# Projections in a row without waits on TensorE, a recurrence whose first round is a product made beforehand, and heads on four row tiles

**Profile.** One profiled execution on the slowest core, in us unless ns is written; L12 is line 12 of the kernel. 1 busy time (PEld: TensorE's weight loads), 2 busy tenths in 40 slices (PEclk: granted clock), 3 DMA queues, 4 the chain that ended last, 5 costly groups with the idle time before them and its releaser, 6 DMA issues.

```text
span 193.0 us, 5300 instructions; the slowest of 8 cores (192.1 to 193.0 us)
## 1 busy us (share of the span) xinstructions
PE 171.6 (89%) x1889; PEld 121.4 (63%) x1889; DVE 147.8 (77%) x647; ACT 140.4 (73%) x509; POOL 17.0 (9%) x44
## 2 busy tenths in 40 slices
PE   6989898879998989999999897889999999979980
PEld 2567675456676756677666675467589768546750
DVE  0397997789997989999879977989650599569532
ACT  3169996169999998897999943388579589249930
POOL 8100011100111011000000132200200000100011
PEclk9999999999999999999999999999999999999997
DMA  5999999999900000000000000000000000000001
GB/s 81 242 321 259 254 286 324 326 343 329 297 31 5 0 2 3 0 3 0 3 3 3 0 3 0 2 3 0 0 3 2 3 0 0 5 0 0 3 0 25
DMA packets 3630, 15.29 MB, mean 79 GB/s; under 512 B 656, under 2 KB 2192, under 8 KB 2704
## 3 DMA queue, kind: packets, MB, share of 16 engines
q1 hardware_dynamic: 3600, 14.90, 26.2%
HBM read 14.83 MB, written 0.07 MB: 77 GB/s over the span
## 4 chain that ended last, share of the span: by engine, by line
PE 50%; ACT 28%; DVE 11%; issue 8%; POOL 2%; POOLq 0%; DVEq 0%
ACT probs L1357 20%; PE turned L1041 11%; PE scores L1006 9%; PE mixed L1061 6%; PE chain_ps L1084 6%; ACT probs_t L1369 5%; PE turned L942 4%; DVE probs L1454 3%; PE scores L1084 3%; PE scores L1240 2%; PE turned L1242 2%; PE scores L958 2%; POOL rstd L932 1%; DVE stats L1481 1%; DVE probs_t L1466 1%
## 5 line engine op out<-in xcount | busy, mean ns | idle before, releaser
L1357 ACT ACTIVATE probs<-probs,minus_max 128x256 f32<-128x256 f32 (+1 forms) x176 | 85.4, 489 | 16.7 <-DVE minus_max L1454 16.7
L1041 PE MATMUL turned<-ident_in,probs 128*128 128x128 f32 x336 | 49.6, 280 | 3.8 <-ACT probs L1357 2.6
L1041 PEld LDWEIGHTS turned<-ident_in,probs 128*128 128x128 f32 x336 | 36.5, 141 | 14.6 <-ACT probs L1357 4.7
L1357 ACT ACTIVATION_READ_ACCUMULATOR probs<-probs,minus_max 128x1 f32 x176 | 33.6, 191 | 0.0
L1369 ACT ACTIVATE probs_t<-turned 128x512 f32<-128x512 f32 (+1 forms) x47 | 26.0, 570 | 3.6 <-PE turned L1041 3.6
L1466 DVE COPY probs_t<-turned 128x512 f32<-128x512 f32 (+1 forms) x41 | 26.5, 659 | 0.8 <-PE turned L1041 0.6
L932 POOL TENSOR_TENSOR rstd<-moments,minus_half 128x1 f32<-128x1 f32 x21 | 11.5, 549 | 159.8 <-DVE moments L1485 159.8
L1454 DVE CUSTOM_DVE_ANT_0 probs<-scores,bias 128x256 f32<-128x256 f32 x64 | 23.4, 420 | 2.3 <-PE scores L1006 2.0
L942 PE MATMUL turned<-filler 128*128 128x384 bf16 x80 | 19.7, 353 | 1.2 <-POOL filler L906 1.2
L1454 DVE CUSTOM_DVE_ANT_0 probs<-scores,zeros 128x256 f32<-128x256 f32 x48 | 17.5, 418 | 0.7 <-PE scores L1021 0.5
L1454 DVE DVE_READ_ACCUMULATOR2_ANT minus_max<- 128x1 f32 x176 | 14.6, 83 | 0.0
(11 more groups left out here) (239 smaller groups left out, 266.7 us busy)
## 6 DMA issues: line engine op xcount, KB each, us to landing
bias<-in_bias SPq DMA_DIRECT2D x4, 2048.0 KB, 32.0
w_l<-in_w_l SPq DMA_DIRECT2D x2, 1024.0 KB, 15.1
rows<-in_rows SPq DMA_DIRECT2D x1, 1024.0 KB, 16.0
rows<-in_rows SPq DMA_DIRECT2D x1, 704.0 KB, 11.8
rows<-in_rows SPq DMA_DIRECT2D x1, 448.0 KB, 7.1
w_l<-in_w_l SPq DMA_DIRECT2D x1, 384.0 KB, 13.6
w_l<-in_early SPq DMA_DIRECT2D x1, 320.0 KB, 5.6
w_l<-in_early SPq DMA_DIRECT2D x1, 192.0 KB, 4.7
```

Source lines behind the costliest of these rows:

```text
L1041: last = pe.transpose(turned[:, half, q * S + c * P:q * S + (c + 1) * P], probs[gi % 2][:, 2 * half + q, c * P:(c + 1) * P], ident[:, :])
L1357: last = act.activation(out, out, ACT.Exp, bias=minus_max_of(a, s, m, slice(pos, pos + 1)), scale=-1.0, accum_out=sums[s][:, head(a, m, po ...
```

**Timings so far.**

| | before |
|---|---|
| time, median of 3 runs | 194.86 us |
| the profiled execution | 194.81 us |
| its span on the slowest core (spans of all eight 192.1 to 193.0) | 193.0 us |
| TensorE busy | 171.6 us (89%) |
| VectorE busy | 147.8 us (77%) |
| ScalarE busy | 140.4 us (73%) |
| mean granted TensorE clock, by core | 0.994 to 1.000 |
| chain of waits, by engine | TensorE 50%, ScalarE 28%, VectorE 11%, issue 8% |

**Computes.**

```python
q, k, v = heads(q_in, Wq, bq), heads(kv_in, Wk, bk), heads(kv_in, Wv, bv)   # projections
scores = jnp.einsum('bhqd,bhkd->bhqk', q, k) * (1.0 / np.sqrt(HD))
attn = jax.nn.softmax(scores, axis=-1)
...
# layer 2
U = (xn @ W_in.T + b_in) @ Bmat

def step(s, u_t):
    s = jax.nn.silu(s @ A.T) + u_t
    return (s, s)
_, states = jax.lax.scan(step, jnp.zeros((builder_state.shape[0], S), U.dtype), U.transpose(1, 0, 2))
ssm_out = jnp.einsum('tbs,sh->bth', states, Cmat)
x = residual + ssm_out
x = x + mod[:, None, :]
...
# layer 3: 16 heads, self attention with a causal mask, then attention to the context
q, k, v = jnp.split(target @ Wqkv, 3, axis=-1)
x = mha(q, k, v, self_mask, NUM_HEADS) @ Wo1 + bo1
```

**Change tried.**

1. Two projections in a row on one lane: the later one waits on TensorE for what the earlier one waited for, and no longer for the earlier one's copy. Where their copies are made by different engines, the later copy waits for the earlier.
2. The recurrence: the product Bmat A is made once beside the `mod_out` step (`input_to_z`); each lane's `l2_u` step then issues one more product, and ScalarE makes round one's Silu straight from it. The loop runs rounds 1 to 12 instead of 0 to 12.
3. Layer 3: the four heads of a group lie on four row tiles and in four banks (query and key weights are no longer permuted for it); each head signals for itself and waits for VectorE's reading of the same head of the group before.
4. The issue orders of the three engines, the split of the copies between VectorE and ScalarE, and the places of a few fillers are new in both phases.

```diff
     def group(self, m):
+        if self.layer == "l3":
+            return [(i, 0, i, m) for i in range(4)]
...
-        banks = range(LANES_BANK) if self.together == 2 else scores_banks(group)
+        banks = range(LANES_BANK)
...
+        previous = self.latest[lane]
+        self.latest[lane] = step
+        if previous is not None and previous.what == "project" and step.what == "project":
+            step.after = previous.after
+            if previous.on_act != step.on_act:
+                step.behind = previous
...
-COPIES1 = "BBAADDDAABADAAAAAABCBCBCDCDDCDCACCBC"
+COPIES1 = "BBAAACCACDCAAAAAAABCBCCCACDDDCCAACBA"
...
-COPIES3 = "DCBCBCBA"
+COPIES3 = "CDBCDBBC"
...
 TENSOR_ORDER3 = (
-    "01010ss1tss0t1vt1vt0vv01100ss1ststvtvt0vv0000000")
+    "010101s0sts1tsvvt111t0vv000s1ststsvtvt0vv0000000")
 SCALAR_ORDER3 = (
-    "00eeeekeeeeeeeKeeeee1K0100eeeeeeeeeeeeKeeeekK00000000")
+    "00eeeeeeKeeekeeeeeee1K1000eeeeeekeeeeeeeeeeK00000000")
 VECTOR_ORDER3 = (
-    "011mmmmm1mmmKmmm0mkmmm1mkK0k00010mmmmmmm1mkmmmKmkmmmmkK000000")
+    "0111mmmmmmmm0kmmmmKmmmm1kK0k01000mmmm1mmmmKmmmmkKmmmmkK0k00000")
...
-                if gi >= 2 and fresh(sig["max_ready"], 4 * (gi + plan.together - 2)):
-                    pe.wait_ge(sig["max_ready"], 4 * (gi + plan.together - 2))
+                if ph == 1 and gi >= 2 and fresh(sig["max_ready"], 4 * gi):
+                    pe.wait_ge(sig["max_ready"], 4 * gi)
...
+                if a.layer == "l3":
+                    for bank, _, i, j in a.group(m):
+                        rows_of = slice(ROW_TILE * i, ROW_TILE * (i + 1))
+                        if gi >= 1 and fresh(sig["max_ready"], 4 * (gi - 1) + i + 1):
+                            pe.wait_ge(sig["max_ready"], 4 * (gi - 1) + i + 1)
+                        pe.matmul(scores[:, bank, 0:S], queries[a, s][rows_of, j, :], keys[a][rows_of, :], start=True, stop=True,
+                                  skip_group_check=True).then_inc(sig["scores_ready"], 1)
+                    return
...
                 elif w == "l2_u":
+                    if s == 0 and fresh(sig["kept1"], len(plan.groups)):
+                        pe.wait_ge(sig["kept1"], len(plan.groups))
+                    pe.matmul(first_z[s], input_to_z[:, :], hidden[:, s, 0, :], start=True, stop=True).then_inc(first_z_ready, 1)
                     last = product(0, P, weight("l2", "bmat"), hidden[:, s, 0, :])
...
                 elif w == "mod_out":
+                    pe.matmul(out[:, P:2 * P], w64[0:NS, 3 * P:4 * P], w64[0:NS, 0:P], start=True, stop=True)
...
             pe.wait_ge(u_ready, TILES)
-            for i in range(ITERATIONS):
-                if i == 1:
+            pe.wait_ge(first_h_ready, TILES)
+            for i in range(1, ITERATIONS):
+                if i == 2:
                     pe.wait_ge(u_twice_ready, TILES)
...
         def scalar_recurrence(act):
-            for i in range(ITERATIONS):
+            lanes = [step.lane for kind, step, _ in PLAN1.tensor_order if kind == "step" and step.what == "l2_u"]
+            for at, lane in enumerate(lanes):
+                act.wait_ge(first_z_ready, at + 1)
+                first = 2 + lane * P
+                end = min(first + P, S + 1)
+                act.activation(h_over_u[1][0:NS, first:end], first_z[lane][0:NS, 0:end - first], ACT.Silu)\
+                    .then_inc(first_h_ready, 1)
+            for i in range(1, ITERATIONS):
...
+                if a.layer == "l3":
+                    src = scores[:, :, 0:S]
+                    dve.wait_ge(sig["scores_ready"], 4 * gi + pos + 1)
...
                 if st.on_pe:
                     dve.wait_ge(sig[f"product_ready{st.lane}"], st.product)
+                    if st.behind is not None:
+                        dve.wait_ge(sig[f"step_done{st.lane}"], st.behind.k)
...
                 elif w == "mod_out":
                     need("rows")
+                    dve.tensor_copy(input_to_z[:, :], bank[:, P:2 * P])
```

More of the change, by code:

```diff
@@ L234, in __init__ @@
         self.others = {}
+        self.behind = None
 PE_STEP = {"spread": 0.12, "l0_ln1": 0.12, "l0_ln2": 0.12, "project": 0.25, "lengths": 0.45, "turn": 0.12, "l0_fc1": 0.25, "l0_fc2": 0.25, "out_projection": 0.25,
@@ L376, in __init__ @@
         self.done = {}
+        self.latest = [None] * TILES
         self.at = {}
@@ L648 @@
 KEPT1 = "ADAAADDADDAADAAADADADDADADADDDDADDDD"
-COPIES1 = "BBAADDDAABADAAAAAABCBCBCDCDDCDCACCBC"
+COPIES1 = "BBAAACCACDCAAAAAAABCBCCCACDDDCCAACBA"
 KEPT3 = "DDDADDDA"
-COPIES3 = "DCBCBCBA"
+COPIES3 = "CDBCDBBC"
 TENSOR_ORDER1 = (
-    "0101011s01ts0t0v0vt0st0vv0t10st0vv0t1vt1v010011010s0ts1t1vtvst0v0v0ts0t0v0v11010ts1t0vv01ts10t11vt1v"
-    "1ts0vv1t1st0vva0tst1vva1tst1vatstvavts0tvvt0vt1vv10000111100s1t1s0tvvt0t1vv1001011")
+    "1000111s01ts0t0vv0ts0t0vv0t10st0v0t1vvt1v010011010s01tst1vvtst0v0v0ts0t00v1v1010ts1t0vv01ts10t11vt1v"
+    "1ts0v1vts1tv0atst0vv1at1svt1vatstvavts0vtvt0vt1vv10000111100s1t1s0tvvt0t1vv1001011")
@@ L655 @@
 SCALAR_ORDER1 = (
-    "1001eeeeeeee0ee0eeeee0ekKkKee0eek1eeeeeke00eeeeke1ekK100011eeeeeeekeK1eeeeeeeekKk0ee0eeeekeeK00ek0Ke"
-    "e11ee100eeeKk1ekK0eeeekee11eKee1Kkeeee11eeK0eeee1eeeeeKeeeeeeeeKe1eeeeeekeeeeKekeeeeeekeeeeeK0eeekee"
-    "eeeKkK10000011111000eeee111eeeeK0eeKeeeeeeK1000111")
+    "0101eeeeeeee0ee0eeeekKee0ekKee0eee1keeKeeK00eeeeK1eekK100011eeeeeeee1KkeeeeeeeeKkK0ee0eeeeeekK00ee0k"
+    "Ke11ee100eeeKk1ekK0eeekeee11eKee1keeKee11eeK0eeee1eeeeeeKeeeeeeKeeeeK1eekeeKeeeKeeekeeeeekeeeeek0eee"
@@ L659 @@
+    "KeeeeeKkK10000011111000eeee111eeeeKk0eeKeeeeeekK1000111")
 VECTOR_ORDER1 = (
-    "0101mm0mmmmm1m1kKmmmmmkKm00mm0mmmmmmmm00K0m0mmKmmmm0Km01001101010101mmmmmmmm00mmmmkmKmmm110mmmKmmm0m"
-    "m010mmmmmmm0m0101mmmmmmmm1011mmm0mmmm1m1kK1k0mmmmmmmm0k1Kmmkmm0mmmmk0K1mmkmmmmmm1K1mmmmkmmmmKmmmmmKm"
-    "mmk10mmmmm0mKmmk0101011100001011mmm1mmmmm1k0mmmkmmm0mmkK1k0101101")
+    "0101mm0mmmmmmk1KmmmkKmmmmm100mmm0mmmmm000mmm0mmkm0kmm01001101010101mm0mmmmmmk0mmmKmmmmm1k10mmmmmmm0m"
+    "010mmmmmmm0m0101mmmmmmmm1011mmm0mmmm1m1kK10kmmmmmmmmk0Kmm1kmmmmmmk01mmmmm0kmmm1mmm1kmmmmmKmmmmmmKmm0"
@@ L663 @@
+    "1Kmmmm0kmmmmk0101011100001011mm1mmmmmm10mmmmkmm0mmkK10011101")
 TENSOR_ORDER3 = (
-    "01010ss1tss0t1vt1vt0vv01100ss1ststvtvt0vv0000000")
+    "010101s0sts1tsvvt111t0vv000s1ststsvtvt0vv0000000")
 SCALAR_ORDER3 = (
-    "00eeeekeeeeeeeKeeeee1K0100eeeeeeeeeeeeKeeeekK00000000")
+    "00eeeeeeKeeekeeeeeee1K1000eeeeeekeeeeeeeeeeK00000000")
 VECTOR_ORDER3 = (
-    "011mmmmm1mmmKmmm0mkmmm1mkK0k00010mmmmmmm1mkmmmKmkmmmmkK000000")
+    "0111mmmmmmmm0kmmmmKmmmm1kK0k01000mmmm1mmmmKmmmmkKmmmmkK0k00000")
@@ L669 @@
 FILLERS1 = (
-    "0050016000210000000000000030000000001000000000000000242000103000000000000000000000000000000000000000"
+    "0050016000210000000000000030000000001000000000000000242000100300000000000000000000000000000000000000"
     "0000000000000000000000000000000000000000000000000000000000000000000000000000000001000000020026000200"
-    "0000000000010041142")
+    "0000000000010040142")
 FILLERS3 = (
-    "000003000000000000000000001003120030000000000000006100000")
+    "000000300000000000000000000013120000000000000000006100000")
@@ L704, in build @@
         w_sb = {k: sb(f"w_{k}", [P, width[k]]) for k in WEIGHTS}
-        w64 = sb("w64", [P, 3 * P])
+        w64 = sb("w64", [P, 4 * P])
+        input_to_z = sb("input_to_z", [P, P])
         rows = sb("rows", [P, len(ROWS), P])
@@ L802, in build @@
         vector_link = sem("vector_link")
-        u_ready, u_twice_ready = sem("u_ready"), sem("u_twice_ready")
+        u_ready, u_twice_ready, first_h_ready = sem("u_ready"), sem("u_twice_ready"), sem("first_h_ready")
+        first_z_ready = sem("first_z_ready")
         z_ready, h_ready, states_ready = sem("z_ready"), sem("h_ready"), sem("states_ready")
@@ L863, in added_to @@
             return added_l3[a] if a.layer == "l3" else causal[:, S - a.seen(s):] if a is L0S else zeros[:, :]
+        first_z = [turned[:, 1, 0:P], mixed[:, 0:P]]
         def tile(buffer, s):
@@ L910, in _ @@
             pool.memset(h_over_u[0][:, :], 0.0).then_inc(consts_made, 1)
-            pool.memset(h_over_u[1][:, 0:1], 0.0).then_inc(consts_made, 1)
+            pool.memset(h_over_u[1][:, 0:2], 0.0).then_inc(consts_made, 1)
             pool.memset(states[:, 0:1], 0.0).then_inc(consts_made, 1)
@@ L1001, in core_scores @@
                         mask_bank(s, bank)
-                heads = [(2 * ((gi + w) % 2) + u, v, i, j) for w in range(plan.together) for u, v, i, j in a.group(m + w)]
+                if a.layer == "l3":
[6 more added lines that the diff above has]
+                    return
+                heads = [(2 * ((gi + w) % 2) + u, v, i, j) for w in range(2) for u, v, i, j in a.group(m + w)]
                 heads.sort(key=lambda place: place[1])
@@ L1157, in lane_step @@
                     if ph != REDO:
-                        pe.wait_ge(h_ready, len(STRETCHES) * ITERATIONS)
```

(43 more changed lines are left out.)

**Forecast.** One long dependency chain over TensorE, VectorE and ScalarE was taken to bound the kernel, so only the last-ending wait pays: 194.86 - 0.5 - 0.3 - 1.0 + 0.4 = 193.5, with new orders and copy split 193.3 us, range 191.8 to 194.9.

**Outcome.** The edit cost 0.62% of the run time.

| | before | after |
|---|---|---|
| time, median | 195.0 us (6 runs, 194.54 to 195.56) | 195.91 us (6 runs, 195.44 to 197.38) |
| ratio to the kernel before | | 1.0062, 95% interval 1.0034 to 1.0089 |
| the profiled execution, spans of the cores | 194.81 us, 192.1 to 193.0 | 196.79 us, 192.6 to 195.2 |
| span of the middle core of a run, median over runs | 192.6 us (27 runs) | 192.95 us |
| ScalarE busy / VectorE busy on the slowest core | 140.4 / 147.8 us | 142.2 / 145.9 us |

The account below looks back on a forecast made before the run.

Parts of the forecast that it names:

- One round of the recurrence fewer: Recurrence: first round made from a product issued beside the input product; one 0.71 us round goes, less about 0.15 us: -0.5 us.
- The query projection at the start: Start: query projection no longer waits for the same lane's key copy, starts some 0.4 us earlier: -0.3 us after later losses.
- Four row tiles bring VectorE forward by 0.5 us: Layer 3 scores: four heads on four row tiles take about 0.6 us, each signalled for itself: -0.5 us in each of two attentions.
- waiting head by head costs 0.4 us later: Layer 3: each group fills all four banks, so TensorE waits for VectorE's heads: +0.4 us over the six later groups.
- The strongest way to the other side: Last layer: lost score double buffering stalls TensorE some 0.5 us in six later groups, 3 us, about 196.0 us; slower: chance 0.13.
- the new orders: New issue orders and the other split of copies between VectorE and ScalarE: a little more gain, taking 193.5 to 193.3 us.

**Why the prediction was wrong.**

**Main cause.** The time rose because the change moved TensorE's last instruction, its wait in the closing barrier, into a block of code that has to be fetched after the jump over a branch that is never taken. Every core ends some 2.0 us later for it (1.7 to 2.7 us), which is more than the 1.6 us that the changed work saves. It was shown from both sides. 16 filler instructions in the branch that is never taken, which move the end by as many places, made the middle core of the changed kernel end 2.0 us earlier (192.95 to 190.98 us) and brought the time from 195.91 to 194.67 us; 244 such instructions, put into the kernel before so that its end lies at the same place of a block, made it slower from 194.97 to 197.04 us. That this instruction is the first of a block of 256 is inferred: the drain just ahead of it is on time, ends 12 and 16 places further on are on time, and ends 256 places further on are late again. The late end less the saved work makes 0.4 us, which is what the middle core lost (192.6 to 192.95 us). The rest of the 0.9 us lies with the slowest core, which is 1.2 us behind the middle one where it was 0.6 us behind before.

**Second cause.** On one to three cores of a run the granted TensorE clock falls to half in the last attention, which costs such a core 1.9 us (1.3 us where the fall is half as long), and the time is that of the slowest core. In front of it TensorE stands idle for 1.15 us in one piece, where the longest piece was 0.37 us before. With the end of the code on time in both, nine instead of three filler matmuls in that lull left no core of 80 with a mean clock under 0.985, against 20 of 80 without them, and the time went from 194.67 to 193.73 us. The Trainium skill, page "TensorE: Matmul & The Clock Gate", section "What's actually happening", puts the clock down to how busy the engine has been; the trace agrees in that filling the lull took the long falls away (20 of 80 cores, then none). That a shorter fall remains in six of ten runs (8 of 80 cores, 6 of 80 without the fillers) was not followed up: the change also spreads the second group's scores over 1.73 us there, and no run tells what that adds.

Point by point:

- *One round of the recurrence fewer, less 0.15 us for the extra products ahead of it: -0.5 us.* Right: the recurrence takes 0.69 us less, a whole round.
- *The query projection at the start no longer behind the copy of the keys: -0.3 us.* Right in mechanism: counted from a core's first key product, the query projection starts 0.5 us sooner (0.4 predicted). Its worth can't be told apart from the cost of the extra products and from the new orders, as all act ahead of the recurrence. For the projection and the extra products together 0.15 us was forecast; the recurrence starts 0.15 us earlier in the median over cores, and 0.42 us earlier when counted from the first key product.
- *Four row tiles bring VectorE forward by 0.5 us at the start of each attention of layer 3; waiting head by head costs 0.4 us later: -0.6 us net.* Four heads took 0.71 us (0.6 predicted), VectorE starts 0.45 us sooner in the last attention, and layer 3 is 0.07 us longer before its first scores and then 0.44 and 0.42 us shorter: 0.79 us net. The direction and the start are right; how much of it is the row tiles' and how much the new issue orders', no run takes apart.
- *The strongest way to the other side was the loss of the second pair of score banks, which would stall TensorE for 3 us.* It does make TensorE wait, but the stages that hold it became shorter on every core that kept its clock. Not the reason; that its forecast of 196.0 us lies 0.1 us from the measured time is chance.
- *The sum.* 194.86 - 0.5 - 0.3 - 0.6 was to give 193.5, with 0.2 more for the new orders 193.3 us. The work did shrink by 1.63 us against 1.6. **The step that failed is that the sum went straight from the work to the time.** It took the 3.0 us behind the output's store for fixed, where 5.0 us were measured, and it took the clock in the gaps for fixed, though the change moves projections out of one gap and changes the number of instructions. With the end on time alone the changed kernel takes 194.67 us, with the lull filled as well 193.73 us, 0.4 us above the forecast, and in three of the four runs in which no clock falls 192.7 to 192.8 us. So the forecast of the work came out, and the step from the work to the time did not.

**What to carry to other kernels.**

Where a program ends with a jump over code that is not run, compare the time from the output's store to the end of the span before and after every edit: if it grew by some 2 us, move the end of the code with a few instructions in the branch that is not taken, and measure again. When a change closes waits on TensorE by moving matmuls forward, look at what lull they leave behind, and at the granted clock core by core; the time is that of the one core that lost it. A saving of 1 to 2 us is not to be read from the time until both are the same in the two kernels.

**What the runs showed of the hardware that had not been expected.**

- Instructions that never run change the time: 244 of them add 2.07 us, and 16 of them take 2.0 us off the middle core of the changed kernel.
- After TensorE's jump each kernel loads one more 16 KB block of its code, 0.6 to 0.9 us after the jump's record has ended. In the kernel before, and in the changed kernel with its end 16 places on, it comes too and nobody waits for it; after the change the last instruction does, and runs 1.2 to 1.5 us after the block has landed.
- The same program, with the same data flow on all cores, keeps the full clock on five to seven cores and falls to half on the others, and which ones changes from run to run. Of 48 cores in six runs of the changed kernel 10 had a mean clock under 0.985.
